# A decoder layer on eight cores: second weight group by chunks, waits on exponentials by tile, and a reordered quantised tail

### What does this kernel compute?

```python
def attention(x):                      # 16 query heads, 8 key/value heads, head size 128
    q, k, v = rms_norm(x @ Wq.T), rms_norm(x @ Wk.T), x @ Wv.T
    scores = einsum(q, k) * 128 ** -0.5      # masked in one tile of 128 x 128
    return softmax(scores) @ v @ Wo.T

def ssm(ctx, z):                       # state space block, 256 channels, 16 states
    u = silu(conv4(ctx @ in_proj.T) + conv_b)
    dt_low, Bm, Cm = split(u @ x_proj.T)
    dt = softplus(dt_low @ dt_proj.T + dt_b)
    y = scan(state = exp(dt * A) * state + dt * u * Bm, y = state . Cm)
    return (y + D * u) * silu(z)

def ffn(x):
    def ternary(w):
        scale = maximum(mean(abs(w)), 1e-5)
        return scale * clip(round(w / scale), -1, 1)
    h = square(relu(x @ ternary(c_fc)))           # 256 -> 1024
    hmax = maximum(max(h, -1), 1e-5)
    h = round(h / hmax * 255) / 255 * hmax
    return h @ ternary(c_proj)                    # 1024 -> 256

x = layernorm(x + attention(x))
x = layernorm(x + ssm(ctx, x))
x = layernorm(x + ffn(x))
```

### What was edited?

- The second weight group (step 1) is loaded by two DMAs, one for each chunk of 128 input channels, and projected chunk by chunk over both token tiles, not tile by tile over both chunks.
- `exp_done` becomes one semaphore for each token tile; the scores of tile t wait for the exponentials of tile t alone.
- The sum of the weights' magnitudes is one product with two result columns, with the factor 1/(HID*FF) in `ones`; VectorE adds the columns.
- The ternary first weights are a Sign on ScalarE of the scaled weights less the rounding constant (in place of a rounding on ScalarE and a clip on VectorE). Its second half moves from ahead of the gate's exponentials to behind them.
- The second weights are scaled by GpSimd (before: ScalarE). ScalarE makes the first half ternary by Sign; GpSimd rounds and VectorE clips the other half alone.
- Small moves: the last `sum_states` from VectorE to GpSimd, `input_floor` ahead of `relu_half(0)`, `round_first_half` ahead of `input_factor`, both halves of the transposed activations taken by VectorE, and the 8 dummy products ahead of the gated product are gone. `dA_ready` counts half chunks.

```diff
-FILL = (30, 6, 8, 20)
+FILL = (30, 6, 20)
...
-            load_weights(1)
+            for c in range(HC):
+                sp.dma_start(w_sb[:, 1, c], w_qkvT[0][:, c]).then_inc(second_in[c], 16)
...
-            def round_second(h):
-
-                pool.wait_ge(w2_scaled, h + 1)
-                pool.wait_ge(ternary_ready, 2)
+            def scale_second(h):
+
+                pool.wait_ge(winv_ready, 2)
+                pool.wait_ge(gated_ready, 1)
                 half = slice(h * FC // 2, (h + 1) * FC // 2)
-                nc.gpsimd.tensor_scalar(w2q[:, half], pr_sb[:, half], -ROUND, 1.0, ALU.add, ALU.mult)\
+                nc.gpsimd.tensor_scalar(pr_sb[:, half], pr_sb[:, half], winv[:, 1:2], ROUND, ALU.mult, ALU.add)\
+                    .then_inc(w2_scaled, 1)
+
+            def round_second():
+
+                pool.wait_ge(w2_scaled, 2)
+                nc.gpsimd.tensor_scalar(w2q[:, FC // 2:], pr_sb[:, FC // 2:], -ROUND, 1.0, ALU.add, ALU.mult)\
                     .then_inc(w2_rounded, 1)
...
             pair_states(pool, 1)
-            round_second(0)
-            round_second(1)
+            sum_states(pool, 1)
+            scale_second(0)
+            scale_second(1)
+            round_second()
...
-                elif t + 1 == LT:
-                    last.then_inc(exp_done, 1)
+                else:
+                    last.then_inc(exp_done[t], 1)
...
-            def round_first(h):
-
+            def sign_first(h):
+
+                act.wait_ge(eps_ready, 3)
                 act.wait_ge(w1_scaled, 1)
-                nc.scalar.activation(w1r[:, :, halves[h]], fc_sb[:, :, halves[h]], ACT.Copy, bias=-ROUND)\
-                    .then_inc(w1_rounded, 1)
-
-            def scale_second(h):
-
-                act.wait_ge(winv_ready, 2)
-                half = slice(h * FC // 2, (h + 1) * FC // 2)
-                nc.scalar.activation(pr_sb[:, half], pr_sb[:, half], ACT.Copy, bias=ROUND, scale=winv[:, 1:2])\
-                    .then_inc(w2_scaled, 1)
+                nc.scalar.activation(w1q[:, :, halves[h]], fc_sb[:, :, halves[h]], ACT.Sign, bias=unround[:, :])\
+                    .then_inc(w1_ternary, 1)
+
+            def sign_second():
+
+                act.wait_ge(w2_scaled, 1)
+                nc.scalar.activation(w2q[:, 0:FC // 2], pr_sb[:, 0:FC // 2], ACT.Sign, bias=unround[:, :])\
+                    .then_inc(w2_ternary[0], 1)
...
             rstd_of(0, 1)
-            round_first(1)
             gate_exps()
             gate_log1p()
             gate_sigmoid()
-            scale_second(0)
+            sign_first(1)
             first_parts(0)
             first_parts(1)
-            scale_second(1)
+            sign_second()
             rstd_of(1, 0)
             scale_x2()
             square_half(0)
             square_half(1)
             round_half()
-            take_act_T()
...
             apply_gated(0)
-            sum_states(dve, 1)
             apply_gated(1)
             apply_rest()
             state_output(1)
             times_y()
             magnitude_of(1)
             times_gate()
-            clip_first(0)
-            clip_first(1)
             second_parts(0)
             second_parts(1)
             moments(1, 0)
+            input_floor()
             relu_half(0)
-            input_floor()
             first_half_max()
             relu_half(1)
             input_scale()
             invert_scale()
+            round_first_half()
             input_factor()
-            round_first_half()
             scaled_identity()
+            take_act_T(0)
             clip_second()
-            take_act_T()
+            take_act_T(1)
...
+            def project_second():
+
+                for c in range(HC):
+                    pe.wait_ge(second_in[c], 16)
+                    for t in range(LT):
+                        reach(pe, qkv_ready[t], 1)
+                        last = nc.tensor.matmul(PA[:, t, :], xT_sb[:, c, t * P:(t + 1) * P], w_sb[:, 1, c],
                                                 start=(c == 0), stop=(c == HC - 1))
                         if c == HC - 1:
                             last.then_inc(proj_done, 1)
...
-                for h in range(2):
-                    last = nc.tensor.matmul(totals[k], ones[:, :], asum[:, k, h:h + 1], start=(h == 0), stop=(h == 1))
-                last.then_inc(abs_summed, 1)
+                nc.tensor.matmul(totals[k], ones[:, :], asum[:, k, :], start=True, stop=True).then_inc(abs_summed, 1)
...
-                reach(pe, exp_done, s)
...
                 for t in range(LT):
-
+                    reach(pe, exp_done[t], s)
...
             def gated_product():
 
-                keep_warm(FILL[2])
                 pe.wait_ge(centre_ready, 2)
...
-                pe.wait_ge(ternary_ready, 3)
                 for c in range(FC):
+                    pe.wait_ge(w2_ternary[c // (FC // 2)], 1)
                     pe.wait_ge(act_qT_ready[c // (FC // 2)], 1)
...
-            project(1, 0)
-            project(1, 1)
+            project_second()
```

More of the change, by code:

```diff
@@ L115, in decoder_layer @@
         eps_ln = sb("eps_ln", [P, 1])
+        unround = sb("unround", [P, 1])
         wqk = sb("wqk", [P, 1])
@@ L165, in decoder_layer @@
         rounded16 = [softplus[:, 2 * k:2 * k + 2].rearrange("p k c l -> p (k c l)") for k in range(2)]
-        w1r = rounded16[0].bitcast(bf16).rearrange("p (c n) -> p c n", c=HC)
+        w1_abs = rounded16[0].bitcast(bf16).rearrange("p (c n) -> p c n", c=HC)
         w1q = w_parts[0].rearrange("p r c n -> p (r c n)").rearrange("p (c n) -> p c n", c=HC)
@@ L199, in decoder_layer @@
         mx = PB[:, 1, L:L + LT * REP]
-        totals = [PB[:, 1, L + 8:L + 9], PC[:, 1, 0:1]]
+        totals = [PB[:, 1, L + 8:L + 10], PC[:, 1, 0:2]]
         PD = ctx.enter_context(nc.psum_tensor("PD", [P, 2, 512], f32))
@@ L210, in decoder_layer @@
         tile_in = sem("tile_in")
-        w_in = [None] + [sem(f"w{g}_in") for g in range(1, KV_HEADS)]
+        second_in = [sem(f"second{c}_in") for c in range(HC)]
+        w_in = [None, None] + [sem(f"w{g}_in") for g in range(2, KV_HEADS)]
         wo_in = sem("wo_in")
@@ L277, in decoder_layer @@
         nbias_ready = sem("nbias_ready")
-        exp_done = sem("exp_done")
+        exp_done = [sem(f"exp{t}_done") for t in range(LT)]
         rsinv_ready = sem("rsinv_ready")
@@ L303, in decoder_layer @@
         w1_scaled = sem("w1_scaled")
-        w1_rounded = sem("w1_rounded")
+        w1_ternary = sem("w1_ternary")
         w2_scaled = sem("w2_scaled")
         w2_rounded = sem("w2_rounded")
-        ternary_ready = sem("ternary_ready")
+        w2_ternary = [sem(f"w2_ternary_half{h}") for h in range(2)]
         wo_done = sem("wo_done")
@@ L646, in decay @@
                                                 scale=A[:, i, q * SN + n:q * SN + n + 1])
-                if first > 0:
-                    last.then_inc(dA_ready, 1)
+                last.then_inc(dA_ready, 1)
             def sum_magnitudes(k, h):
                 act.wait_ge(ffn_in[k][h], 16)
-                w, q, rows = ((fc_sb, w1r, HC // 2), (pr_sb, w2q, FC // 2))[k]
+                w, q, rows = ((fc_sb, w1_abs, HC // 2), (pr_sb, w2q, FC // 2))[k]
                 half = slice(h * rows, (h + 1) * rows)
@@ L764, in round_half @@
                     .then_inc(rounded[1], 1)
[L766 to L770, removed]
             take_qkv(0)
@@ L878, in _ @@
             scale_first()
-            round_first(0)
+            sign_first(0)
             take_last_attn(0)
@@ L907, in _ @@
             nc.vector.memset(eps_ln[:, :], LN_EPS).then_inc(eps_ready, 1)
-            nc.vector.memset(ones[:, :], 1.0).then_inc(ones_ready, 1)
+            nc.vector.memset(unround[:, :], -ROUND).then_inc(eps_ready, 1)
+            nc.vector.memset(ones[:, :], 1.0 / (HID * FF)).then_inc(ones_ready, 1)
             def take_qkv(s):
@@ L995, in scan @@
                     dve.wait_ge(dBu_ready, min(k + 1, CHUNKS - 1))
-                dve.wait_ge(dA_ready, k + 1)
+                dve.wait_ge(dA_ready, 2 * (k + 1))
                 nc.vector.tensor_tensor_scan(st[:, :, :].rearrange("p n l -> p (n l)"),
@@ L1075, in magnitude_of @@
                 dve.wait_ge(abs_summed, k + 1)
-                nc.vector.tensor_scalar(wscale[:, k:k + 1], totals[k], 1.0 / (HID * FF), Q_EPS,
-                                        ALU.mult, ALU.max).then_inc(wscale_ready, 1)
+                nc.vector.tensor_scalar(wscale[:, k:k + 1], totals[k][:, 0:1], totals[k][:, 1:2], Q_EPS,
+                                        ALU.add, ALU.max).then_inc(wscale_ready, 1)
                 dve.wait_ge(wscale_ready, k + 1)
@@ L1094, in input_floor @@
                     .then_inc(floor_ready, 1)
[L1096 to L1100, removed]
             def clip_second():
-                dve.wait_ge(w2_rounded, 2)
-                nc.vector.tensor_scalar(w2q, w2q, -1.0, 1.0, ALU.max, ALU.min).then_inc(ternary_ready, 1)
```

(25 more changed lines are left out.)

### What does the profiler show before the change?

One profiled execution on the slowest core, in us unless ns is written; L12 is line 12 of the kernel. 1 busy time (PEld: TensorE's weight loads), 2 busy tenths in 40 slices (PEclk: granted clock), 3 DMA queues, 4 the chain that ended last, 5 costly groups with the idle time before them and its releaser, 6 DMA issues.

```text
span 110.3 us, 1788 instructions; the slowest of 8 cores (109.2 to 110.3 us)
## 1 busy us (share of the span) xinstructions
PE 100.3 (91%) x511; PEld 72.4 (66%) x511; DVE 90.7 (82%) x166; ACT 90.4 (82%) x289; POOL 51.1 (46%) x65
## 2 busy tenths in 40 slices
PE   5999989989979998998999998999999999989650
PEld 5745437466738766847866865897677788877520
DVE  0006997898998999796999999999999998888941
ACT  4009849996989999999999999997999799888720
POOL 7005150897149409979816213803794342407000
PEclk9999999999999999999999999999999999999996
DMA  2997960291468945999750000000000000000001
GB/s 50 263 272 257 311 196 10 39 293 61 114 103 222 279 188 222 336 351 369 294 199 6 0 0 0 0 0 6 0 0 3 0 0 0 6 0 3 0 0 48
DMA packets 3548, 12.41 MB, mean 113 GB/s; under 512 B 426, under 2 KB 594, under 8 KB 3410
## 3 DMA queue, kind: packets, MB, share of 16 engines
q1 hardware_dynamic: 3538, 12.29, 36.1%
HBM read 12.13 MB, written 0.16 MB: 111 GB/s over the span
## 4 chain that ended last, share of the span: by engine, by line
PE 58%; DVE 24%; issue 7%; ACT 5%; DMA 3%; DVEq 0%; ACTq 0%
PE PA L1513 13%; PE PC L1452 10%; PE PD L1493 7%; PE PA L1397 6%; DVE st L997 6%; PE PA L1385 4%; PE PA L1408 4%; DMA xw<-in_x_w_first 3%; DVE PB L955 3%; PE PD L1476 3%; DVE A L1029 2%; PE PB L1430 2%; DVE dBu L354 2%; PE PD L1488 2%; DVE kT L950 1%
## 5 line engine op out<-in xcount | busy, mean ns | idle before, releaser
L997 DVE TENSOR_TENSOR_SCAN st<-dA,dBu 128x1024 f32<-128x1024 f32 x8 | 19.6, 2452 | 0.1
L630 ACT ACTIVATE probs<-PC,nbias,rinv 128x256 f32<-128x256 f32 x32 | 17.6, 563 | 0.3 <-DVE nbias L961 0.2
L1452 PE MATMUL PC<-kT,qT 128*128 128x256 f32 x64 | 15.7, 386 | 2.4 <-issue 1.1
L1452 PEld LDWEIGHTS PC<-kT,qT 128*128 128x128 f32 x64 | 11.6, 190 | 7.8 <-issue 5.2
L505 POOL TENSOR_SCALAR probs<-probs,rsinv 128x256 f32<-128x256 f32 x24 | 12.0, 519 | 8.6 <-DVE rsinv L1113 8.6
L515 POOL TENSOR_TENSOR y_acc<-y_acc,prod 128x512 f32<-128x512 f32 x6 | 10.6, 1772 | 10.6 <-DVE prod L1008 10.6
L569 ACT ACTIVATE square<-qkv 128x128 bf16<-128x128 f32 x48 | 14.2, 297 | 1.1 <-DVE qkv L914 0.9
L1513 PE MATMUL PA<-wo_sb,attnT 128*128 128x256 f32 x64 | 14.8, 379 | 0.0
L1493 PE MATMUL PD<-pT,qkv 128*128 128x512 f32 x28 | 13.3, 598 | 0.7 <-DVE pT L983 0.7
L645 ACT ACTIVATE dA<-dt,A 128x255 f32<-128x255 f32 x32 | 13.9, 504 | 0.0
L1513 PEld LDWEIGHTS PA<-wo_sb,attnT 128*128 128x128 f32 x64 | 11.8, 190 | 1.9 <-issue 0.5
(11 more groups left out here) (181 smaller groups left out, 220.0 us busy)
## 6 DMA issues: line engine op xcount, KB each, us to landing
w_sb<-in_w_qkvT SPq DMA_DIRECT2D x7, 512.0 KB, 7.6
b_all<-b_scratch SPq DMA_DIRECT2D x4, 512.0 KB, 10.8
wo_sb<-in_w_oT SPq DMA_DIRECT2D x1, 2048.0 KB, 18.9
c_all<-c_scratch SPq DMA_DIRECT2D x4, 256.0 KB, 11.7
w_sb<-in_c_fc SPq DMA_DIRECT2D x2, 512.0 KB, 18.7
w_sb<-in_c_projT SPq DMA_DIRECT2D x2, 512.0 KB, 6.2
xw<-in_x_w_first SPq DMA_DIRECT2D x2, 384.0 KB, 4.5
par<-in_params_ctx SPq DMA_DIRECT2D x1, 322.5 KB, 6.6
```

What stands on the lines that cost most here:

```text
L630: last = nc.scalar.activation(probs[:, s % 2, t, j], PC[:, t, j * L:(j + 1) * L], ACT.Exp, bias=nbias[:, s % 2, k:k + 1], scale=rinv[:, s ...
L997: nc.vector.tensor_tensor_scan(st[:, :, :].rearrange("p n l -> p (n l)"), dA[:, k % 2].rearrange("p n l -> p (n l)"), dBu[:, k % 2].rearra ...
L1452: nc.tensor.matmul(PC[:, t, j * L:(j + 1) * L], qT[:, j * L + t * P:j * L + (t + 1) * P], kT[:, :], start=(j == 0), stop=False, skip_group ...
```

### How fast was the old version?

| what | value |
|---|---|
| median of 3 runs (range) | 112.16 us (111.91 to 113.41) |
| the profiled execution's own time | 112.04 us |
| its span in the profile, slowest core | 110.3 us (all cores 109.2 to 110.3) |
| TensorE (PE) busy | 100.3 us, 91% |
| VectorE (DVE) busy | 90.7 us, 82% |
| ScalarE (ACT) busy | 90.4 us, 82% |
| GpSimd (POOL) busy | 51.1 us, 46% |
| granted clock of the cores, as a share of 2.4 GHz | 0.991 to 1.0 |
| the chain of work that ended last | PE 58%, DVE 24%, issue 7%, ACT 5%, DMA 3% |

### Did it help?

Faster: a run takes 0.51% less time than it did.

Over 16 runs of each on the same chip the kernel went from 112.28 us to 111.75 us in the median. The ratio is 0.9949, with a 95% interval of 0.9929 to 0.9970: faster by about half a per cent. The ratio leaves out the runs in a slower state of the chip, which the medians hold.

A forecast was written before the change was run, and what follows sets the result against it. Only the serial tail was taken to have something on the path that sets the end: 0.25 us from the gate and about 0.15 us from the floor, about 0.4 us, from 112.16 to 111.75 us; predicted 111.7 us, range 110.9 to 112.4.

The forecast's parts named there:

- The gate comes 0.4 us forward: Serial tail: moving the 1.04 us rounding brings the gate 0.4 us forward; VectorE's magnitude scalars leave the gated product 0.25 us.
- The floor between the two ReLU halves: Serial tail: the 0.21 us floor is taken out of the line between the ReLU halves, about 0.15 us more.
- The clips, the Signs and the earlier rounding of the first half: Serial tail: these lie beside longer waits, ScalarE's rounding of the other half and the x2 product, and give nothing.
- The start buys nothing: Start: TensorE takes the second group without an idle gap; tile 0's projection ends about 0.9 us earlier, with slack; gain 0.
- The freed wait of the scores: Middle: scores waited for exponentials once, 0.5 us, in an early stretch where VectorE comes next in the chain anyway; gain 0.
- the scores' waits for VectorE's kT stay: Middle: scores wait for VectorE's kT as often as for exponentials or more, and the change leaves those waits.
- The dummy products taken out ahead of the gated product: Serial tail: the removed dummy products end before the gated product is ready; no gain or loss counted.
- The case for slower: Tail: GpSimd's slower scaling delays ScalarE's Sign, VectorE's clip holds the last products; about 0.7 us net cost, 112.8 us.

### Why was the prediction right?

The main cause of the measured outcome, 0.53 us less in the median (112.28 to 111.75 us, ratio 0.9949), is the serial tail (from the first norm's statistics to the output's store), which fell from 13.75 to 13.27 us on all 8 cores. With the tail's edits alone the ratio was 0.9938 (0.9903 to 0.9973); with the start's and the middle's alone it was 0.9994 (0.9950 to 1.0037). The forecast was 0.4 us, all of it in the tail. The kernel after met its 111.75 us to the digit, and that is luck: the three runs it started from had a median 0.12 us below that of all 16, and the gain was as much larger than forecast. Step by step it stood as follows.

- **The gate comes 0.4 us forward, and VectorE lets 0.25 us of it through.** It was read from a ScalarE pass of 1.04 us over the weights that stood ahead of the gate's first exponential, and from VectorE being busy with three scalars until 0.25 us before the gated product. Measured: the exponential came 0.38 us forward and the gated product 0.26 us. Both halves were tested. With the pass (now a Sign of 1.13 us) put back ahead of the gate the tail grew by 0.35 us, to 13.62 us. With the three scalars put behind the gated product the tail shrank by a further 0.10 us, to 13.17 us; so they did hold the product back, until ScalarE's third exponential takes over. The 0.26 us hides two small things that the forecast left out and that cancel: the scalar that adds the two magnitude columns takes 0.22 us where the old one took 0.15, which moved the three scalars 0.06 us back, and the gated product starts 0.07 us before the last of them ends.
- **The floor between the two ReLU halves is worth about 0.15 us.** The term was a little too small: with the floor put back alone, the second ReLU started 0.20 us later and the tail grew by 0.20 us, the instruction's whole 0.21 us. No more is to be had there: on core 1 TensorE's up products end at 102.05 us (99.81 + 2.24) and the second ReLU starts at 102.10 us.
- **The clips, the Signs and the earlier rounding of the first half give nothing.** That held to 0.03 us: from the gated product to the first ReLU half it is 3.07 us before and after, and from ScalarE's rounding to the third norm 2.76 and 2.73 us. VectorE and ScalarE each lost over 1 us of busy time with it, and that work had lain beside other waits.
- **The start buys nothing.** The slowest core's time bears this out, but the reading behind it was too narrow. It looked at the slowest core alone, where TensorE goes on without a gap; on six of the eight cores it waited for the second group's load, for up to 1.33 us, and in the profiled executions its products start 0.48 us earlier after the change (10.31 to 9.83 us in the mean). Yet the silu's products, from which GpSimd's weight splitting and the steps behind it are released, start at 18.21 us in the mean of both. What comes after hangs on that chain of VectorE and ScalarE, and not on the second group. Behind its first inputs, the chain varies by two instructions of VectorE, each with two inputs in SBUF: the magnitude of the silu and the subtraction of the split input. Each takes 0.67 to 0.69 us where no instruction of GpSimd was issued shortly ahead of it, and up to 1.65 us (the magnitude) and 1.79 us (the subtraction) where GpSimd's own subtraction was.
- **The freed wait of the scores gives nothing, since VectorE comes next.** The profiled executions agree: the middle, from the silu's products to the first norm's statistics, is 75.56 us in the mean before and 75.54 us after (like with like, 75.63 to 75.66 us on seven cores before and 75.66 to 75.71 us on six after). The forecast also said that the scores' waits for VectorE's kT stay; after the change they are no longer listed, and others of like size stand in their place. What VectorE does there is the negation of A, 128x32 numbers, held for up to 2.4 us while GpSimd subtracts. With it moved ahead of GpSimd's subtraction the middle was 74.9 to 75.0 us on seven of eight cores. Counting nothing for start and middle may be a little too low for an average core: with these two alone its span was 0.19 us shorter (0.04 to 0.33), though the slowest core's time was not.
- **The dummy products taken out ahead of the gated product cost nothing.** They were said to end before that product is ready. After, TensorE starts on it at 98.67 us, 0.57 us behind the gated product's start at 98.10; before it was the same 0.57 us (98.45 and 97.88). The granted clock stays at 0.9 or more of full speed in every slice of the page.
- **The case for slower**, that GpSimd's scaling of the second weights would be so slow that ScalarE waits for it, didn't come: two halves took 2.21 us together, 1.1 us each against ScalarE's 1.14, and ScalarE's Sign of the first half started right behind its second copy of the product's parts. VectorE's clip of the other half ended at 105.08 us on core 1, just as the last products began (105.05), and that last stretch was no longer than before.

What stays open: the second group's earlier start was not isolated. In the run with the start and middle alone it began at 10.30 us in the mean, no earlier than before, since the first loads land at times that differ between executions by 1 us and more. In the four other experiments that kept the load in two chunks it began at 10.11 to 10.35 us, and in the one that put the single load back at 10.61 us. So most of the 0.48 us may be chance; it isn't needed for the gain. Open too is what gave the average core its 0.19 us. A candidate is that the negation of A escapes its hold more often: it did on 11 of 40 cores in the five traces with the new start and middle and the negation in its old place, and on 1 of 16 in the two with the old start and middle. An escape is worth up to 0.7 us, but the counts are too small to show it. And the clips, GpSimd's scaling and the dummy products were not put back one by one; that they give nothing is read from the distances that stayed.

### What carries over to other kernels?

In a serial tail, look for work of another stage that stands in an engine's queue ahead of an instruction whose input is ready: here 0.21 us of it was paid in full, and moving 1.04 us of it was worth 0.26 us, the distance to the next engine's readiness. Busy time taken off an engine elsewhere is worth nothing until the stage's length says so. Where the slowest core changes between executions, compare stage lengths on all cores: here the tail's repeat to 0.02 us, while the spans differ by over 1 us. An average over all cores and executions can show what the slowest core's time hides.

### What did the runs show of the hardware that was not expected?

A VectorE instruction of 128x32 f32 numbers from SBUF to SBUF took 0.17 us by itself and 2.29 us when it was issued 0.1 us behind the start of a GpSimd subtraction of 128x1024; it ended with the GpSimd instruction. Issued in the middle of GpSimd's copy before that (21.95 to 22.99 us, on core 5 of the kernel after) it took 0.53 us, from 22.50 us, and again ended with it. Issued 0.02 us ahead of the subtraction it was not held (0.17 us, on core 1 of the kernel before). A VectorE subtraction of 128x512 with both inputs in SBUF took 0.68 us alone and up to 1.79 us when it was issued 0.03 us behind a GpSimd subtraction of 1.27 us. In the other order GpSimd was the slower one: on core 6 of the kernel before, VectorE's magnitude of the silu was issued at 14.60 us and took its 0.69 us, and GpSimd's subtraction, issued at 14.63 us, took 1.80 us. VectorE's instructions that read PSUM ran their usual time across GpSimd's: the copy of qkv took its 0.68 us in the midst of one (from 15.20 us, on core 0 of the kernel before, with GpSimd's subtraction from 14.36 to 16.02 us).

The Trainium skill, "SBUF — State Buffer", section "Who interferes with whom", says that VectorE and GpSimd share one pair of ports as an exclusive lock held for the whole instruction, that a single-source VectorE operation in a two-port mode takes it, as does one with two SBUF inputs against a GpSimd instruction that reads SBUF, and that the order of issue decides who blocks. The traces agree with that rule: 2.29 us against 0.17, 1.79 us against 0.68, and 1.80 us against GpSimd's 1.27 in the other order. In which mode the negation ran, no run here shows.
